# Four graph layers: attention scores and probabilities times values as fp32 matmuls on halves of the TensorE array

## The diff under test

Queries and keys are kept once, in fp32, without a low part and without zeros. Each score tile becomes one fp32 matmul over the 64 rows of its head: head 0 on rows 0 to 63 of the array, head 1 on rows 64 to 127, the two heads into different PSUM banks. For probabilities times values the operands change places: 64 columns of the values are stationary, the transposed probabilities move (128 columns), and the two heads of a chunk write PSUM partitions 0 to 63 and 64 to 127. The result is transposed, so VectorE copies it to `o_t` and TensorE transposes it back (four transposes a slot) before it is normalised. The rounding of low parts on VectorE goes, ScalarE writes keys in two instructions instead of four, and on VectorE and GpSimd some steps change their order.

```diff
-        q_hi, q_lo = (sb(f"q_{n}", [P, CHUNKS, GROUP * P], F32R) for n in ("hi", "lo"))
-
-        k_hi, k_lo = (sb(f"k_{n}", [P, CHUNKS, GROUP, 2, P], F32R) for n in ("hi", "lo"))
+        q_sb = sb("q_sb", [P, CHUNKS, GROUP * P])
+        k_sb = sb("k_sb", [P, CHUNKS, GROUP * P])
...
+        o_t = sb("o_t", [P, GROUP * CHUNKS * P])
...
+        def score_tile(c, g, h):
+            return score_bank[h][:, (c * GROUP + g) * P:(c * GROUP + g + 1) * P]
...
# ScalarE
-                        ins = biased(q_hi[:, c, :], q_bank(c), qb_col[:, chunk:chunk + 1])
+                        ins = biased(q_sb[:, c, :], q_bank(c), qb_col[:, chunk:chunk + 1])
...
-                        for h, rows in enumerate(HEAD_ROWS):
-                            ins = biased(k_hi[rows, c, :, h, :], k_bank(c, rows), kb_col[rows, chunk:chunk + 1])
+                        ins = biased(k_sb[:, c, :], k_bank(c), kb_col[:, chunk:chunk + 1])
...
# VectorE
-                        ins = biased_low(q_lo[:, c, :], q_bank(c), qb_col[:, chunk:chunk + 1], q_hi[:, c, :])
...
-                            ins = biased_low(k_lo[rows, c, :, h, :], k_bank(c, rows), kb_col[rows, chunk:chunk + 1],
-                                             k_hi[rows, c, :, h, :])
...
+                if slot.on(L_PV):
+
+                    slot.wait(dve, pv_mm, L_PV)
+                    slot.wait(dve, ot_mm, L_PV, 1)
+                    dve.tensor_copy(o_t[:, :], rot[3][:, :]).then_inc(o_t_done, 1)
...
# TensorE
                     for g in range(GROUP):
                         for c in range(CHUNKS):
-                            for h in range(2):
-                                at = ((g * CHUNKS + c) * 2 + h) * HEAD
+                            at = (g * CHUNKS + c) * P
+                            for h, rows in enumerate(HEAD_ROWS):
                                 col = (slot.part(L_PV) * CHUNKS + c) * P + h * HEAD
-                                ins = pe.matmul(rot[3][:, at:at + HEAD], probs_t[:, c, g * 2 + h, :],
-                                                v_sb[:, first + g, col:col + HEAD], start=True, stop=True)
+                                ins = pe.matmul(rot[3][rows, at:at + P], v_sb[:, first + g, col:col + HEAD],
+                                                probs_t[:, c, g * 2 + h, :], start=True, stop=True)
...
+                if slot.on(L_PV):
+
+                    slot.wait(pe, o_t_done, L_PV)
+                    for n in range(GROUP * CHUNKS):
+                        ins = pe.transpose(rot[3][:, n * P:(n + 1) * P], o_t[:, n * P:(n + 1) * P], ident[:, :])
+                    ins.then_inc(ot_mm, 1)
...
                     for c in range(CHUNKS):
                         for g in range(GROUP):
-                            ins = three(score_bank[c][:, g * 2 * P:(g + 1) * 2 * P],
-                                        [a[:, c, g * P:(g + 1) * P] for a in (q_hi, q_lo)],
-                                        [b[:, c, g, :, :].rearrange("p h n -> p (h n)") for b in (k_hi, k_lo)],
-                                        True, True)
+                            cols = slice(g * P, (g + 1) * P)
+
+                            for h, rows in enumerate(HEAD_ROWS):
+                                ins = pe.matmul(score_tile(c, g, h), q_sb[rows, c, cols], k_sb[rows, c, cols],
+                                                start=True, stop=True)
                     ins.then_inc(score_mm, 1)
```

More of the change, by code:

```diff
@@ L198, in q_bank, with k_bank @@
             return rot[0][:, c * GROUP * P:(c + 1) * GROUP * P]
-        def k_bank(c, rows):
-            return rot[2][rows, c * GROUP * P:(c + 1) * GROUP * P].rearrange("p (g n) -> p g n", g=GROUP)
+        def k_bank(c):
+            return rot[2][:, c * GROUP * P:(c + 1) * GROUP * P]
+        def score_tile(c, g, h):
+            return score_bank[h][:, (c * GROUP + g) * P:(c * GROUP + g + 1) * P]
         stage = [probs[:, :, :, :, :].rearrange("p a b t n -> p (a b t n)").rearrange("p (k n) -> p k n", k=KC),
@@ L215, in graph_layers_kernel @@
         u2_done = sem("u2_done")
-        wa_done, k_zero = sem("wa_done"), sem("k_zero")
+        wa_done = sem("wa_done")
         setup_mm, setup_copied = sem("setup_mm"), sem("setup_copied")
@@ L221, in graph_layers_kernel @@
         (s2_mm, q_mm, y1_mm, k_mm, pt0_mm, pt1_mm, att_t_mm, z1_mm, y2_mm, pv_mm, edge_mm, score_mm,
-         z2_mm, xt_mm, v_mm) = (sem(n) for n in (
+         z2_mm, xt_mm, v_mm, ot_mm) = (sem(n) for n in (
             "s2_mm", "q_mm", "y1_mm", "k_mm", "pt0_mm", "pt1_mm", "att_t_mm", "z1_mm", "y2_mm",
-            "pv_mm", "edge_mm", "score_mm", "z2_mm", "xt_mm", "v_mm"))
-        (z0_done, q_hi_done, y1_hi_done, att_exp, k_hi_done, pt0_done, att_t_done, e1_done,
+            "pv_mm", "edge_mm", "score_mm", "z2_mm", "xt_mm", "v_mm", "ot_mm"))
+        (z0_done, q_done, y1_hi_done, att_exp, k_done, pt0_done, att_t_done, e1_done,
          y2_hi_done, score_exp, xt_hi_done, v_done, out_done) = (sem(n) for n in (
-            "z0_done", "q_hi_done", "y1_hi_done", "att_exp", "k_hi_done", "pt0_done", "att_t_done",
+            "z0_done", "q_done", "y1_hi_done", "att_exp", "k_done", "pt0_done", "att_t_done",
             "e1_done", "y2_hi_done", "score_exp", "xt_hi_done", "v_done", "out_done"))
-        (q_lo_done, lrelu_done, att_max_done, att_nmax_done, y1_lo_done, att_inv_done, att_n_done,
-         pt1_done, r1_done, y2_lo_done, o_norm_done, inv_done, edge_max_done, edge_c_done,
+        (lrelu_done, att_max_done, att_nmax_done, y1_lo_done, att_inv_done, att_n_done,
+         pt1_done, r1_done, y2_lo_done, o_t_done, o_norm_done, inv_done, edge_max_done, edge_c_done,
          edge_s_done, edge_b_done, score_nmax_done, x1_done, dots_done,
          x2_done, r2_done, xt_lo_done, x3_done) = (sem(n) for n in (
-            "q_lo_done", "lrelu_done", "att_max_done", "att_nmax_done", "y1_lo_done",
+            "lrelu_done", "att_max_done", "att_nmax_done", "y1_lo_done",
             "att_inv_done", "att_n_done", "pt1_done", "r1_done", "y2_lo_done",
-            "o_norm_done", "inv_done", "edge_max_done", "edge_c_done", "edge_s_done", "edge_b_done",
+            "o_t_done", "o_norm_done", "inv_done", "edge_max_done", "edge_c_done", "edge_s_done", "edge_b_done",
             "score_nmax_done", "x1_done", "dots_done", "x2_done",
@@ L246, in graph_layers_kernel @@
             "e1m_done", "r1_sum_done", "x2b_done", "x4_init", "x4_done"))
-        k_lo_done, neg_mean_done, out_shift_done = sem("k_lo_done"), sem("neg_mean_done"), sem("out_shift_done")
+        neg_mean_done, out_shift_done = sem("neg_mean_done"), sem("out_shift_done")
         w_order = ["w1", "w2", "wv", "wq", "wk"]
@@ L315, in _ @@
             pool.wait_ge(ident_zero, 4)
-            for k in (k_hi, k_lo):
-                pool.memset(k[:, :, :, :, :].bitcast(F32), 0.0).then_inc(k_zero, 1)
             pool.affine_select(out=ident[:, :], in_=ident[:, :], compare_op=ALU.not_equal, fill=1.0,
@@ L393, in emit @@
                         .then_inc(r1_sum_done, 1)
+                if slot.on(L_V):
+                    slot.wait(pool, x3_done, L_V)
+                    stored = (slot.graph(L_V) - slot.part(L_V) - BUFS) * (16 // GROUP) + 16
+                    if not (isinstance(stored, int) and stored <= 0):
+                        pool.wait_ge(out_stored[slot.part(L_V)], stored)
+                    pool.tensor_tensor(x4[:, slot.buf(L_V, BUFS), :], x3[:, slot.buf(L_V, 2), :],
+                                       bv_row[:, :], ALU.add).then_inc(x4_init, 1)
                 if slot.on(L_PV):
@@ L401, in emit @@
                     pool.tensor_tensor(res, res, o_norm[:, :, :], ALU.add).then_inc(x4_done, 1)
[L402 to L409, removed]
                 low_x(Slot(slot.base, slot.offset + 1))
@@ L429, in split_weight @@
                 act.activation(weights[w_order[n]][0][:, :, :], stage[n % 2], ACT.Copy).then_inc(w_hi_done, 1)
-            act.wait_ge(k_zero, 2)
             act.wait_ge(setup_mm, 1)
@@ L461, in emit @@
                         chunk = slot.part(L_QK) * CHUNKS + c
-                        ins = biased(q_hi[:, c, :], q_bank(c), qb_col[:, chunk:chunk + 1])
-                    ins.then_inc(q_hi_done, 1)
+                        ins = biased(q_sb[:, c, :], q_bank(c), qb_col[:, chunk:chunk + 1])
+                    ins.then_inc(q_done, 1)
                 if slot.on(L_GAT):
@@ L481, in emit @@
                         chunk = slot.part(L_QK) * CHUNKS + c
-                        for h, rows in enumerate(HEAD_ROWS):
-                            ins = biased(k_hi[rows, c, :, h, :], k_bank(c, rows), kb_col[rows, chunk:chunk + 1])
-                    ins.then_inc(k_hi_done, 1)
+                        ins = biased(k_sb[:, c, :], k_bank(c), kb_col[:, chunk:chunk + 1])
+                    ins.then_inc(k_done, 1)
                 if slot.on(L_ATT):
@@ L545, in emit @@
                     slot.wait(act, inv_done, L_QK, 2)
[L546 to L553, removed]
```

(49 more changed lines are left out.)

## The computation

```python
q = (x @ Wq + bq).reshape(b, n, H, HD)      # H, HD = 8, 64
k = (x @ Wk + bk).reshape(b, n, H, HD)
v = (x @ Wv + bv).reshape(b, n, H, HD)
scores = jnp.einsum('bihd,bjhd->bhij', q, k) / jnp.sqrt(jnp.float32(HD))
mask = jnp.where(adj == 0, jnp.float32(-1000000000.0), jnp.float32(0.0))
weights = jax.nn.softmax(scores + mask[None, None, :, :], axis=-1)
out = jnp.einsum('bhij,bjhd->bihd', weights, v)
x = _layernorm(x + out.reshape(b, n, H * HD), axis=-1)
```

## Baseline

| | before |
|---|---|
| median of 3 runs (lowest to highest) | 2856.92 us (2856.85 to 2857.3) |
| profiled execution: its own time / its span | 2855.93 us / 2854.1 us |
| TensorE matmul (PE) busy | 2773.0 us, 97% |
| TensorE weight load (PEld) busy | 2514.3 us, 88% |
| VectorE (DVE) busy | 2151.3 us, 75% |
| ScalarE (ACT) busy | 1631.1 us, 57% |
| GpSimd (POOL) busy | 1507.2 us, 53% |
| granted TensorE clock | 0.99 |

### One profiled run, no edit

How to read it: one execution, slowest core, us unless ns; L and a number is a source line. 1 busy time by engine, 2 the same in 40 slices (tenths; PEclk the granted TensorE clock), 3 DMA queues, 4 the chain that set the end, 5 groups by cost and what they waited for, 6 DMA issues and landing times.

```text
span 2854.1 us, 59257 instructions
## 1 busy us (share of the span) xinstructions
PE 2773.0 (97%) x18569; PEld 2514.3 (88%) x18569; DVE 2151.3 (75%) x6805; ACT 1631.1 (57%) x4616; POOL 1507.2 (53%) x1808
## 2 busy tenths in 40 slices
PE   4899999999999999999999999999999999999996
PEld 3799998999999999999999999899999999999986
DVE  7777777777777777777777777777777777777763
ACT  3455656655555556556555555655555555556553
POOL 6555555545545555555555555555555555555541
PEclk9999999999999999999999999999999999999997
DMA  3000000000000000000000000000000000000000
GB/s 119 16 20 27 30 18 26 29 18 26 28 20 26 26 22 26 26 22 26 26 22 26 26 22 26 20 27 26 18 26 29 18 26 29 18 26 29 9 16 23
DMA packets 41471, 74.06 MB, mean 26 GB/s; under 512 B 5584, under 2 KB 5712, under 8 KB 41424
## 3 DMA queue, kind: packets, MB, share of 16 engines
q1 hardware_dynamic: 41424, 73.49, 7.9%
HBM read 39.92 MB, written 33.55 MB: 26 GB/s over the span
## 4 chain that ended last, share of the span: by engine, by line
PE 96%; DVE 1%; issue 1%; ACT 1%; DMA 0%; POOL 0%; ACTq 0%; SPq 0%; POOLq 0%; DVEq 0%
PE rot L812 22%; PE rot L814 22%; PE rot L813 22%; PE rot L912 9%; PE rot L920 4%; PE rot L869 4%; PE score L812 2%; PE score L813 2%; PE score L814 2%; PE rot L961 2%; PE rot L889 2%; PE rot L893 2%; PE att_bank L942 0%; PE s_bank L877 0%; DMA probs<-in_L_gnn_W 0%
## 5 line engine op out<-in xcount | busy, mean ns | idle before, releaser
L337 POOL TENSOR_TENSOR ve<-mv,eps_col 128x1 f32<-128x1 f32 (+1 forms) x448 | 95.2, 212 | 679.6 <-DVE mv L609 351.2
L359 POOL TENSOR_TENSOR x2b<-x,bias 128x512 f32<-128x512 f32 x128 | 216.4, 1690 | 448.5 <-DVE x L657 448.5
L812 PE MATMUL rot<-w_hi,y_hi 128*128 128x512 f32 x1024 | 426.5, 417 | 5.4 <-DVE y_lo L649 4.6
L814 PE MATMUL rot<-w_hi,y_lo 128*128 128x512 f32 x1024 | 404.4, 395 | 0.0
L813 PE MATMUL rot<-w_lo,y_hi 128*128 128x512 f32 x1024 | 402.8, 393 | 0.0
L437 ACT ACTIVATE k_hi<-rot,kb_col 64x256 fp32r<-64x256 f32 x512 | 240.5, 470 | 271.6 <-PE rot L814 266.7
L551 ACT ACTIVATE probs<-score,sc_nmax 128x128 f32<-128x128 f32 x1024 | 357.8, 371 | 11.4 <-DVE sc_nmax L773 11.4
L599 DVE SCALAR_TENSOR_TENSOR k_lo<-rot,kb_col,k_hi 64x256 fp32r<-64x256 f32 x512 | 247.5, 483 | 93.3 <-ACT k_hi L437 87.7
L912 PEld LDWEIGHTS rot<-v_sb,probs_t 128*128 128x128 f32 x2048 | 241.5, 194 | 69.8 <-issue 58.5
L812 PE MATMUL rot<-xt_hi,wk_hi 128*128 128x256 f32 x1024 | 299.8, 293 | 0.0
L599 DVE SCALAR_TENSOR_TENSOR q_lo<-rot,qb_col,q_hi 128x256 fp32r<-128x256 f32 x256 | 112.1, 479 | 239.9 <-ACT q_hi L437 239.9
(11 more groups left out here) (122 smaller groups left out, 8383.2 us busy)
## 6 DMA issues: line engine op xcount, KB each, us to landing
x_in<-in_x SPq DMA_DIRECT2D x128, 256.0 KB, 2.6
out_x<-x SPq DMA_DIRECT2D x128, 256.0 KB, 2.1
probs<-in_L_gnn_W SPq DMA_DIRECT2D x1, 1024.0 KB, 7.6
v_sb<-in_L_gnn_weight SPq DMA_DIRECT2D x1, 1024.0 KB, 7.1
probs<-in_L_gnn_Wv SPq DMA_DIRECT2D x1, 1024.0 KB, 5.5
v_sb<-in_L_gnn_Wq SPq DMA_DIRECT2D x1, 1024.0 KB, 5.4
probs<-in_L_gnn_Wk SPq DMA_DIRECT2D x1, 1024.0 KB, 5.1
x<-in_L_gnn_a SPq DMA_DIRECT2D x1, 512.0 KB, 4.6
```

Of the source, the lines that this page charges most:

```text
L359: pool.tensor_tensor(x2b[:, :], x2[:, slot.buf(L_GCN, 2), :], bias2[:, :], ALU.add)\
L812: pe.matmul(outp, lh, rh, start=first, stop=False)
L814: return pe.matmul(outp, ll, rh, start=False, stop=last)
```

## Forecast, written ahead of the run

TensorE was taken to bound the kernel; two stages at 1.09 us plus 0.35 for transposes, less 1.80 and 1.52, gave -0.79 us a graph, -101 us over 128 graphs: 2756 us, 8 times in 10 between 2725 and 2870.

## On the chip

Change in run time: -3.1%.

The changed kernel takes 2767.31 us (median of four runs, 2765.43 to 2768.19) against 2856.89 us: ratio 0.9685, 95% interval 0.9669 to 0.9702, or 89.6 us less. The span of the profiled execution falls by 87.7 us, from 2854.1 to 2766.4 us.

A forecast was written before the change was run, and what follows sets the result against it.

The forecast's parts named there:

- 8.5: Values and scores stages: 16 instructions side by side on halves take about 8.5 steps, 0.93 us.
- TensorE bounds the kernel: Chain that ended last is 96% TensorE; graphs follow each other on it every 21.4 us with almost no gap.
- instructions on the two halves overlap: Values and scores: instructions on different array halves run side by side, 1.09 us a stage with entry and exit.
- no overlap at all: Both stages: 16 x 0.109 = 1.74 us plus 0.16, balance +0.83 us a graph, ending at 2963 us; slower given 0.24.
- gain on TensorE: TensorE's time for one graph: 1.09 + 1.09 + 0.35 - 1.80 - 1.52 = -0.79 us, -101 us over 128 graphs.
- the transposes back: TensorE, behind the values stage: four more transposes a graph cost 0.35 us.
- The change-over between full array and halves: Values and scores stages: 0.08 us for each entry and exit, as first matmuls after a switch last 0.47, not 0.39 us.
- A gain by way of ScalarE: ScalarE, 57% busy, has slack, so rounding work taken from it should pay nothing by itself.
- the rounding that VectorE no longer does: VectorE, 75% busy, has slack, so taking rounding work from it should pay nothing by itself.

## Afterwards

### Why the kernel became faster, and where the forecast was off

**The main cause is two instructions at a time on the halves of the array.** The changed kernel takes 2767.31 us, 89.6 us less than before. With the same instructions ordered so that all of one half come before all of the other, it took 2899.02 us, more than the kernel before. So the 16 smaller instructions are no bargain in themselves: each takes the step of 0.109 us that an fp32 instruction of 128 columns takes on the full array. In the changed kernel they start in pairs 6 or 7 ns apart and make 8 steps (the forecast had 8.5, with the two instructions of one matmul in order). That TensorE bounds the kernel (96% of the chain that ended last, before and after) and that instructions on the two halves overlap, the forecast had right; the way it could have ended slower, no overlap at all, did not occur. The Trainium skill, "TensorE: Matmul & The Clock Gate", Part 3, "The mechanism", says that matmuls on different tiles of the array overlap with starts some 4 ns apart; the trace agrees that they overlap, with 6 to 7 ns between the starts.

**The gain on TensorE was forecast too large.** The sum was -0.79 us a graph from TensorE alone. Measured are -0.785 for the values stage, -0.422 for the scores, +0.438 for the transposes back and +0.276 in the stretches behind and ahead of the two stages (0.048, 0.173 and 0.055), which is -0.49 us. Two terms were mis-sized:

- The change-over between full array and halves. It was put at 0.08 us each way, four times, from a first matmul that lasts 0.47 instead of 0.39 us after a change of stage on the full array, which shows no change to halves. Into the column halves and out of them it costs 0.08 and 0.05 us, but into the row halves 0.17 and out of them 0.055, and inside each stage the first pair needs 0.16 to 0.21 us instead of 0.11 and the last pair 0.21 until the next stage starts. With them the scores gain 0.19 us a graph, not 0.43, which is most of what is missing; the values stage gained about what was forecast (0.74 against 0.71). (The 0.08 us into the column halves is not in the -0.49: it falls into a wait for ScalarE, told below.)
- The transposes back. They were put at 0.35 us, by four transposes that a dense stage follows, and cost 0.44 us.

The weight loads show what the change-over is. Ahead of the scores, TensorE's weight load in a slot of before and of after (idle time ahead of it and its releaser in brackets):

```profile
1510.59 0.14 PEld L942 LDWEIGHTS att_bank<-ident,att_n 128*128 128x128 f32 x1
1510.82 0.19 PEld L812 LDWEIGHTS score<-k_hi,q_hi 128*128 128x128 f32 x1
```

```profile
1510.70 0.14 PEld L932 LDWEIGHTS att_bank<-ident,att_n 128*128 128x128 f32 x1
1511.01 0.19 PEld L944 LDWEIGHTS score<-k_sb,q_sb 64*128 64x128 f32 x2 [0.17 <-issue]
```

Before, the scores' weights are loaded when the transpose ahead of them starts (1510.82); after, 0.20 us after it has started (1510.81). The Trainium skill, "TensorEngine Tiling (Array Packing)", "Key Properties", says that a change of the tiling mode drains TensorE; the trace fits that, with 0.05 to 0.17 us for each of the four changes.

**A gain by way of ScalarE was forecast as nothing, and was 28 us.** This is the step of the forecast that failed. It gave the other engines slack (ScalarE 57% busy), saw almost no gap on TensorE, and concluded that work taken from them pays nothing by itself. But the copies of the transposed probabilities, which the values stage waits for, stand behind the key writes in ScalarE's order, and in the kernel before TensorE waited there 0.23 us a graph: the values stage started 0.46 us after the last dense matmul, whose step is 0.23 us, and 0.10 to 0.14 us after the second copy had ended. The wait hardly shows as idle time, since the dense matmul's record lasts 0.39 us. Padded keys took four writes of 64 rows, 1.92 us; plain keys take two of 128 rows, 0.84 us. With the four writes put back into the changed kernel it took 2795.79 us, 28 us more: 0.15 us a graph ahead of the values stage (18 us), and 9 us at the end, behind the last graph's layer-1 aggregation, where TensorE's idle time for these copies is 10.0 us with four writes and 5.2 with two. What that run still gains on the kernel before, 60 us, is about TensorE's own -0.49 us x 127 = -62 us, so the rounding that VectorE no longer does indeed paid nothing that can be seen.

**So the total came close in part by luck: two errors offset each other.** 2756 us were forecast, 2767 us measured. TensorE alone would have given about 2795 us; ScalarE's part brought back most of the difference.

**Both parts pay, but they overlap.** The scores part alone took 2789.37 us (67 us faster than before) and the values part alone 2821.78 us (34 us faster), together 101 us against 89.6 for both. Most of the difference is the entry into the column halves, 0.08 us a graph: with the old values stage the shorter key writes take away the whole wait of 0.23 us, with the new one 0.15.

### What to carry to other kernels

Matmuls with 64 contraction rows or 64 weight columns are worth putting on halves of the array when neighbours in program order use different halves; order the loop so that the half alternates fastest, as here all of one half ahead of the other turned 3% faster into 1.5% slower. Charge each stage on halves with its change-overs (here 0.13 us at the borders of the stage on column halves and 0.23 for row halves, and with the slower first and last pair 0.28 and 0.43 us beyond the eight steps of 0.109 us); by this sum, which no run varied, many matmuls in one stage pay better than few. And slack in an engine's busy share is no proof that its work is free: look at what stands ahead, in that engine's own order, of the result for which the bottleneck waits.

### What the runs showed of the hardware that was not expected

- With all of one half ahead of all of the other, the second half began with the fifth of the first half's eight instructions, three instructions early, in both stages (1510.503 beside 1510.497, and 1514.396 beside 1514.391). The records don't name the half; it is read from the spacing, and from the first record of each row, which is longer than the others (0.32 against 0.27 us for the values). The Trainium skill, "TensorE: Matmul & The Clock Gate", Part 3, "The mechanism", says that matmuls start strictly in program order; across halves these starts do not fit that, and the measurement decides.
- A ScalarE write of 64 rows and 256 columns takes as long as one of 128 rows: 0.47 us each, so 1.92 us for four and 0.84 us for two.
- Near the end, where TensorE waits more, the granted clock was 0.83 in a window of 20 us of the kernel before and of the one with four key writes (a mean over stretches at 2.4 and at 1.2 GHz), and 1.00, all at 2.4 GHz, in the corresponding window of the changed kernel. Of the 9 us at the end, 4.8 are TensorE's idle time for the copies of the probabilities; how much of the rest is the clock was not separated.
